# Attention and mixture of experts on eight cores: the second layer norm's mean folded into the key, query and value weights, its scale into later steps

## What was changed

For each group the `zc` step (two passes over 128x128, on VectorE for groups 0, 1 and 3 and on GpSimd for group 2) is gone. The transposes read `xs` itself. Once, GpSimd makes a centring matrix times the norm's weight (`cm`), TensorE multiplies it by the key, query and value weights (`wc`, 384 columns) and ScalarE copies the product out. The row scale goes to the copy of the values; in keys and queries it cancels in the root-mean-square norm, but for that norm's epsilon, which becomes a term for each row: five small GpSimd operations for each group, added in the second `rms` step, which is a `scalar_tensor_tensor` now. `SCHEDULE` is another one from its 51st entry on, banks included, and only its first differing entries are shown here.

```diff
-        "zc": "vvpv",
...
-takeq.1 choose.1 negm.1 exp.0 xn.4 exp.1 xn.5 xn.6 xn.7 select.0 scores.2@0 top.2 ...
+takeq.1 choose.1 cm.0 negm.1 exp.0 xn.4 exp.1 xn.5 xn.6 scores.2@5 takevo.0 xn.7 ...
...
-        def centre(eng, g):
-            eng.wait_ge(zroot_ready, g + 1)
-            for t in (2 * g, 2 * g + 1):
-                ins = eng.tensor_scalar(tmp[:, t, :], xs[:, t, :], mv[:, t, 0:1], zr[:, 1, t:t + 1], ALU.subtract, ALU.mult)
-            ins.then_inc(side_signal("zc", g), 1)
...
+                    def row_eps(to, of):
+                        return pool.tensor_scalar(to, of, RMS_EPS * (1.0 + RMS_EPS), RMS_EPS * RMS_EPS * LN_EPS, ALU.mult, ALU.add)
+                    pool.wait_ge(zroot_ready, n + 1)
+                    for a in range(2):
+                        row_eps(er[SLOT * a:SLOT * a + R, n, 2:3], mv[P - R:P, 2 * n, 1:2]).then_inc(er_ready, 1)
+                        row_eps(er[SLOT * a + R:SLOT * a + SLOT, n, 2:3], mv[0:R, 2 * n + 1, 1:2]).then_inc(er_ready, 1)
+                        pool.wait_ge(er_ready, 5 * n + 2 * a + 2)
+                    row_eps(er[:, n, 0:2], mv[:, 2 * n:2 * n + 2, 1]).then_inc(er_ready, 1)
+                elif what == "cm":
+                    pool.wait_ge(wa_in, 16)
+                    pool.wait_ge(const_ready, 1)
+                    pool.tensor_scalar(cm[:], ident[:], 1.0 / D, col[:, 3:4], ALU.subtract, ALU.mult).then_inc(cm_ready, 1)
...
-                    nc.scalar.activation(zTs[:, n % 2].rearrange("p (b q) -> p b q", b=2), bass.AP(b.tensor, b.offset, [list(b.ap[0]), [P - R, 2], [1, P + R]]),
-                                         ACT.Copy, scale=col[:, 3:4]).then_inc(zT_ready, 1)
+                    nc.scalar.copy(zTs[:, n % 2].rearrange("p (b q) -> p b q", b=2),
+                                   bass.AP(b.tensor, b.offset, [list(b.ap[0]), [P - R, 2], [1, P + R]])).then_inc(zT_ready, 1)
+                elif what == "takewc":
+                    act.wait_ge(wc_done, 1)
+                    nc.scalar.copy(wc[:], bank_of("wc", 0)[:, 0:3 * P]).then_inc(wc_ready, 1)
...
+                    act.wait_ge(zroot_ready, n + 1)
                     for h in range(2):
-                        ins = nc.scalar.copy(vg[:, 2 * n + h, :, 0:2 * HD], b[:, h * P:(h + 1) * P].rearrange("p (n d) -> p n d", n=PAIRS))
+                        ins = nc.scalar.activation(vg[:, 2 * n + h, :, 0:2 * HD], b[:, h * P:(h + 1) * P].rearrange("p (n d) -> p n d", n=PAIRS),
+                                                   ACT.Copy, scale=zr[:, 1, 2 * n + h:2 * n + h + 1])
...
-                        ins = v.tensor_scalar(val[:, g], val[:, g], 1.0 / HD, RMS_EPS, ALU.mult, ALU.add)
+                        dve.wait_ge(er_ready, 5 * (g + 1))
+                        v3 = val[:, g].rearrange("p (n h) -> p n h", n=3)
+                        ins = v.scalar_tensor_tensor(out=v3, in0=v3, scalar=1.0 / HD, in1=er[:, g].unsqueeze(2).to_broadcast([P, 3, H]),
+                                                     op0=ALU.mult, op1=ALU.add)
...
-                    wait_sides(pe, "zc", g)
+                    pe.wait_ge(x1_ready, 2 * g + 2)
                     for h in range(2):
-                        last = turn(bank[:, h * P:(h + 1) * P], tmp[:, 2 * g + h, :])
+                        last = turn(bank[:, h * P:(h + 1) * P], xs[:, 2 * g + h, :])
...
+                elif what == "wc":
+                    pe.wait_ge(cm_ready, 1)
+                    pe.wait_ge(wf_in, 32)
+                    mm(bank_of(what, n)[:, 0:3 * P], cm[:], w[:, W_COLS["wq"][0]:W_COLS["wv"][0] + P], start=True, stop=True).then_inc(wc_done, 1)
...
-                        last = mm(bank_of(what, n)[:, i * P:(i + 1) * P], zTs[:, g % 2, at:at + P], W(wn), start=True, stop=True)
+                        last = mm(bank_of(what, n)[:, i * P:(i + 1) * P], zTs[:, g % 2, at:at + P], wc[:, wn * P:(wn + 1) * P], start=True, stop=True)
```

More of the change, by code:

```diff
@@ L157 @@
 xn.2 takeX.0 xn.3 ln.4 q.0@2 ln.5 ln.6 xT.1@5 ln.7 takeq.0 agg.2 takefold.1 root.2 scores.0@2 takeX.1 scores.1@6 top.0 choose.0 q.1@1 top.1 negm.0 vo.0@3
-takeq.1 choose.1 negm.1 exp.0 xn.4 exp.1 xn.5 xn.6 xn.7 select.0 scores.2@0 top.2 select.1 takevo.0 xT.2@2 takeX.2 negm.2 scores.3@5 bias.0 choose.2 turn.0@1
-top.3 choose.3 turn.1@3 q.2@2 takeT.0 exp.2 av.0@7 takeT.1 rden.0 av.1@1 takeq.2 scores.4@3 negm.3 exp.3 select.2 rden.1 x1.0 x1.1 stats.0 select.3 stats.1
-turn.2@2 top.4 z.0 scores.5@5 negm.4 choose.4 takeT.2 av.2@7 turn.3@1 exp.4 zroot.0 top.5 scores.6@3 rden.2 zc.0 select.4 takeT.3 choose.5 negm.5 zT.0@0 exp.5
@@ L161 @@
[L161 to L180, removed]
@@ L181 @@
-out.4 down.6@1 down.7@4 out.5 out.6 out.7
+takeq.1 choose.1 cm.0 negm.1 exp.0 xn.4 exp.1 xn.5 xn.6 scores.2@5 takevo.0 xn.7 xT.2@1 scores.3@0 takeX.2 select.0 top.2 select.1 negm.2 choose.2 turn.0@3
+bias.0 turn.1@4 top.3 q.2@1 choose.3 negm.3 takeT.0 av.0@6 lower.0 takeT.1 exp.2 takeq.2 av.1@2 exp.3 rden.0 scores.4@4 select.2 rden.1 nqk.0 x1.0 scores.5@6
+x1.1 select.3 turn.2@0 stats.0 top.4 stats.1 choose.4 top.5 turn.3@3 wc.0@2 takeT.2 negm.4 av.2@0 choose.5 takeT.3 bias.1 negm.5 exp.4 exp.5 rden.2 av.3@3
@@ new lines @@
+takewc.0 zT.0@1 takez.0 select.4 x1.2 rden.3 scores.6@4 select.5 z.0 turn.4@6 x1.3 scores.7@0 stats.2 top.6 takeT.4 stats.3 choose.6 zroot.0 zT.1@3 negm.6
+kq.0@6 vo.1@7 exp.6 z.1 top.7 choose.7 takez.1 takekq.0 zroot.1 kq.1@5 rms.0 negm.7 takevo.1 turn.5@3 select.6 exp.7 takeT.5 v.0@6 av.4@7 rms.1 turn.6@1
+av.5@0 select.7 seed.0 takekq.1 rms.2 rden.4 takeT.6 turn.7@2 rms.3 x1.4 rms.4 rms.5 stats.4 rms.6 seed.1 takeV.0 kn.0 hi.0 rms.7 rden.5 rms.8 x1.5 rms.9
+av.6@4 stats.5 takeT.7 kn.1 zT.2@6 av.7@2 moreh.0 r1.0 mid.0 takez.2 z.2 hi.1 lo.0 r1.1 kq.2@3 mid.1 more.0 keyT.0@6 zroot.2 qT.0@5 rden.6 more.1 lo.1 moreh.1
@@ new lines @@
+takekq.2 x1.6 keyT.1@3 rden.7 takeK.0 stats.6 rms.10 rms.11 x1.7 takeQ.0 takeK.1 keyT.2@4 seed.2 takeK.2 keyT.3@0 takeK.3 stats.7 m.0@1 qT.1@5 z.3 rms.12
+zT.3@7 rms.13 rms.14 kn.2 takeQ.1 mr.0 m.1@5 v.1@3 hi.2 mr.1 v.2@2 m.2@0 m.3@5 r1.2 takez.3 kq.3@7 mr.2 zroot.3 takeV.1 moreh.2 mid.2 mr.3 takeV.2 m.4@0
+takekq.3 v.3@2 rms.15 more.2 takeV.3 most.0 lo.2 rms.16 qT2.0@3 most.1 takeQ2.0 seed.3 m.5@6 keyT.4@2 qT2.1@3 qT.2@5 mr.4 takeQ2.1 rms.17 takeK.4 s2.0@3
+idle.3@0 most.2 rms.18 takeQ.2 keyT.5@2 rms.19 kn.3 m.6@0 e2.0 mr.5 takeK.5 s2.1@6 s2.2@2 v2.0@5 hi.3 mr.6 most.3 r1.3 e2.1 e2.2 m.7@0 moreh.3 s2.3@6 v2.1
@@ new lines @@
+mid.3 qT2.2@2 mr.7 e2.3 lo.3 v2.2 more.3 takeQ2.2 v2.3 sums.0 qT2.3@2 m.8@6 qT.3@0 takeQ2.3 keyT.6@5 takeQ.3 m.9@0 mr.8 keyT.7@7 takeK.6 m.10@4 s2.4@2 most.4
+mr.9 takeK.7 e2.4 m.11@6 mr.10 s2.5@0 mr.11 e2.5 m.12@4 back.0@2 mr.12 s2.6@0 e2.6 v2.4@3 qT2.4@6 m.13@0 mr.13 inverse.0 s2.7@4 e2.7 takeQ2.4 v2.5 m.14@4
+most.5 qT2.5@6 v2.6 mr.14 takeQ2.5 v2.7 s2.8@6 m.15@0 sums.1 e2.8 s2.9@4 back.1@3 m.16@6 heads.0 e2.9 mr.15 v2.8@2 s2.10@0 mr.16 m.17@4 e2.10 most.6 v2.9
+mr.17 qT2.6@6 s2.11@0 y.0 takeQ2.6 s2.12@6 y.1 e2.11 m.18@4 v2.10 mr.18 v2.11 inverse.1 heads.1 e2.12 m.19@0 s2.13@4 mr.19 root.3 s2.14@6 aoT.0@3 e2.13 v2.12
@@ new lines @@
+s2.15@4 s2.16@0 e2.14 e2.15 v2.13 takeA.0 v2.14 e2.16 most.7 v2.15 s2.17@6 s2.18@4 sums.2 v2.16@0 e2.17 y.2 s2.19@1 qT2.7@6 e2.18 e2.19 takeQ2.7 proj.0@3
+s2.20@4 x2.0 s2.21@6 x2.1 v2.17 e2.20 root.4 v2.18 v2.19 s2.22@4 e2.21 x2.2 s2.23@1 s2.24@6 xfT.0@3 v2.20 v2.21 e2.22 e2.23 e2.24 v2.22 takeF.0 s2.25@4
+s2.26@1 e2.25 v2.23 v2.24 e2.26 s2.27@6 s2.28@4 gate.0@3 e2.27 e2.28 s2.29@1 logits.0 v2.25 base.0 v2.26 v2.27 v2.28 logits.1 logits.2 e2.29 logits.3 table.0
+v2.29 logits.4 win.0 back.2@7 win.1 sums.3 hb.0@6 win.2 back.3@4 inverse.2 heads.2 hb.1@2 hb.2@3 act.0 inverse.3 heads.3 gtanh.0 aoT.1@1 act.1 takeA.1 hb.3@7
@@ new lines @@
+act.2 act.3 weights.0 proj.1@1 weights.1 silu.0 hb.4@0 x2.3 x2.4 hb.5@6 weights.2 root.5 act.4 act.5 win.3 weights.3 x2.5 win.4 weights.4 base.1 hb.6@4
+xfT.1@0 takeF.1 weights.5 hb.7@7 glu.0 weights.6 act.6 hb.8@6 gate.1@5 act.7 logits.5 hb.9@4 logits.6 hb.10@1 logits.7 hb.11@0 weights.7 hb.12@3 act.8
+logits.8 logits.9 win.5 win.6 down.0@5 gtanh.1 act.9 weights.8 act.10 act.11 win.7 act.12 hb.13@2 down.1@0 weights.9 act.13 weights.10 win.8 weights.11
+hb.14@6 win.9 weights.12 silu.1 weights.13 out.0 glu.1 down.2@3 hb.15@7 down.3@1 weights.14 act.14 down.4@2 act.15 out.1 out.2 down.5@3 down.6@4 weights.15
@@ L182 @@
+weights.16 weights.17 out.3 down.7@6 out.4 out.5 out.6 out.7
 """
@@ L274, in build @@
         rden = sb("rden", [P, NT])
+        cm = sb("cm", [P, P])
+        wc = sb("wc", [P, 3 * P])
+        er = sb("er", [P, NG, 3])
         zTs = sb("zTs", [P, 2, 2 * (P + R)])
@@ L361, in build @@
         negm_ready = sem("negm_ready")
+        cm_ready = sem("cm_ready")
+        wc_done = sem("wc_done")
+        wc_ready = sem("wc_ready")
+        er_ready = sem("er_ready")
         zT_done = sem("zT_done")
@@ L632, in _ @@
                     clear_values(pool)
-                elif what == "zc":
-                    centre(pool, n)
```

(16 more changed lines are left out.)

## The computation

```python
x = x + attn_top8(_layernorm(x), Wq, bq, Wk, bk, Wv, bv, Wo, bo)
x = x + ffn(_layernorm(x), ...)

def _layernorm(x, axis=-1, eps=1e-05):
    m = jnp.mean(x, axis=axis, keepdims=True)
    v = jnp.var(x, axis=axis, keepdims=True)
    return (x - m) / jnp.sqrt(v + eps)

# in ffn: HEADS = 16, HD = 8, EPS = 1.1920929e-07
def _rms(x, w):
    return x * jax.lax.rsqrt(jnp.mean(x * x, axis=-1, keepdims=True) + EPS) * w
h = _rms(x, n1_w)
heads = lambda w_: (h @ w_.T).reshape(B, T, HEADS, HD).transpose(0, 2, 1, 3)
q = _rms(heads(wq), qn_w)
k = _rms(heads(wk), kn_w)
v = heads(wv)
# causal softmax(q k^T / sqrt(HD)) v, then wo, residual, norm, 4 experts weighted by their top 2
```

## Baseline

| what | value |
|---|---|
| time, median of 3 runs | 98.61 us (98.59 to 98.77) |
| the profiled execution | 98.89 us |
| span of its slowest core | 97.1 us (the cores lie between 96.4 and 97.1) |
| PE busy in the span | 89.3 us, 92% |
| VectorE (DVE) busy | 80.3 us, 83% |
| ScalarE (ACT) busy | 63.0 us, 65% |
| GpSimd (POOL) busy | 30.0 us, 31% |

### Its profile

The page is one execution under the profiler, slowest core; times in us unless marked ns, Lnnn a source line. Parts: engine busy times, 40 slices in busy tenths (PEclk is TensorE's granted clock), DMA queues, the critical chain, the costliest instruction groups (busy, mean ns, idle before and its releaser), DMA issues. The chain is left out here.

```text
span 97.1 us, 3255 instructions; the slowest of 8 cores (96.4 to 97.1 us)
## 1 busy us (share of the span) xinstructions
PE 89.3 (92%) x1266; PEld 67.1 (69%) x1266; DVE 80.3 (83%) x266; ACT 63.0 (65%) x140; POOL 30.0 (31%) x83
## 2 busy tenths in 40 slices
PE   5968999999989999998998898989999999999990
PEld 6865857748777999865664564444467778999990
DVE  6268999999999988979999999999995435589851
ACT  1515665337786888996889559377788998557310
POOL 6572463413240397446626410101022200200000
PEclk9999999999999999999999999999999999999999
DMA  0969997000000000000000000000000000000000
GB/s 1 282 117 337 299 255 252 14 0 7 7 0 0 24 0 10 1 10 7 0 0 7 0 7 0 0 7 0 0 7 7 0 7 3 0 0 7 3 27 27
DMA packets 2384, 4.19 MB, mean 43 GB/s; under 512 B 320, under 2 KB 1856, under 8 KB 2368
## 3 DMA queue, kind: packets, MB, share of 16 engines
q1 hardware_dynamic: 1936, 3.64, 12.8%
q10 hardware_dynamic: 432, 0.34, 1.4%
HBM read 3.72 MB, written 0.13 MB: 40 GB/s over the span
## 5 line engine op out<-in xcount | busy, mean ns | idle before, releaser
L862 DVE TENSOR_REDUCE mx<-ps 128x2 f32<-128x1024 f32 (+1 forms) x20 | 23.7, 1217 | 0.3
L738 ACT ACTIVATE pt<-ps 128x512 f32<-128x512 f32 (+3 forms) x30 | 18.9, 685 | 2.7 <-PE ps L1191 1.5
L1205 PE MATMUL ps<-pt,vg 128*32 128x128 f32 (+3 forms) x240 | 11.3, 301 | 0.0
L1108 PE MATMUL ps<-xT,qT 128*128 128x512 f32 (+3 forms) x24 | 9.3, 502 | 0.6 <-ACT qT L671 0.3
L1123 PE MATMUL ps<-vo,pselT 128*128 128x129 f32 x72 | 9.4, 279 | 0.3 <-ACT kq L705 0.3
L1123 PEld LDWEIGHTS ps<-vo,pselT 128*128 128x128 f32 x72 | 8.7, 191 | 1.4 <-ACT kq L705 0.5
L1176 PE MATMUL ps<-kst,qst 64*64 64x512 bf16 (+1 forms) x96 | 8.7, 359 | 0.6 <-ACT pt L738 0.2
L1191 PEld LDWEIGHTS ps<-qst,kst 64*128 64x128 bf16 x240 | 5.3, 94 | 5.6 <-DVE mx L862 2.0
L1191 PE MATMUL ps<-qst,kst 64*128 64x64 bf16 (+3 forms) x240 | 8.1, 196 | 0.8 <-DVE mx L862 0.4
L683 ACT ACTIVATE prob<-ps,negm 128x128 f32<-128x128 f32 (+7 forms) x8 | 5.8, 743 | 4.5 <-DVE repl L793 4.2
L762 ACT ACTIVATE hid<-ps 128x256 f32<-128x256 f32 (+1 forms) x12 | 4.4, 366 | 4.2 <-PE ps L1238 4.1
(11 more groups left out here) (175 smaller groups left out, 204.7 us busy)
## 6 DMA issues: line engine op xcount, KB each, us to landing
w<-in_wts SPq DMA_DIRECT2D x1, 1024.0 KB, 11.3
w<-in_wts SPq DMA_DIRECT2D x1, 962.0 KB, 8.0
xq<-in_xp SPq DMA_DIRECT2D x1, 640.0 KB, 5.2
xs<-in_x SPq DMA_DIRECT2D x2, 128.0 KB, 3.6
xs<-in_x SPq DMA_DIRECT2D x1, 256.0 KB, 5.8
cst<-in_place SPq DMA_DIRECT2D x1, 160.0 KB, 7.9
w<-in_wqkvo ACTq DMA_DIRECT2D x1, 132.0 KB, 3.7
w<-in_wqkvo ACTq DMA_DIRECT2D x1, 128.0 KB, 3.9
```

The source lines that it names most:

```text
L738: nc.scalar.activation(pt[:, n % NPT, :, :, 0:wdt], two("s2", n, 2 * CH).rearrange("p (a n q) -> p a n q", a=2, n=4)[:, :, :, 0:wdt], ACT. ...
L862: v.tensor_reduce(mx[:, g, p:p + pairs, part_].rearrange("p (i y) -> p y i", y=2), two("m", n, 2 * CH).rearrange("p (y i k) -> p y i k", y ...
L1108: last = mm(bank[:, 0:wdt], qT[:, n * P:(n + 1) * P], xT[:, k0:k0 + wdt], start=True, stop=not diag)
L1205: last = mm(bank[32 * i:32 * i + 32, :, at:at + half], vg[:, kb, 4 * quad + i, :], pt[:, n % NPT, :, i, 0:half], start=first, stop=final)
```

## Expected

VectorE was taken to set the pace, TensorE close behind. Passes removed, 2.05 us, less 0.2 for the norm steps, gave 1.85; about two thirds, 1.2 us, off 98.61 gave 97.4 us, range 96.3 to 98.6.

## Timing with the edit

The edit saved 1.3% of the run time.

The kernel takes 97.18 us (median of 9 runs, 97.05 to 97.97) where the one before takes 98.62 us (10 runs): 1.44 us less, a ratio of 0.987 with a 95% interval of 0.985 to 0.989. The profiled execution took 97.66 us. Its slowest core, number 0, has a span of 95.9 us and is 0.8 us behind core 1 at the first row maximum already (42.0 against 41.2 us). The other seven lie between 94.5 and 95.3 us (before: 96.4 to 97.1 us). So where a position in time matters, core 1 is compared with core 1: 96.6 us before, 95.1 us after.

A forecast was written before the change was run, and what follows sets the result against it.

The forecast's parts named there:

- six centring passes: On VectorE: removing six passes of 0.342 us each takes off 2.05 us in all.
- The factor of two thirds: VectorE and TensorE alternate as limit and late work is rearranged, so 1.2 us of VectorE's 1.85 us was counted.
- The second norm step: On VectorE: becomes a scalar_tensor_tensor of 0.242 us against 0.198, so four cost about 0.2 us more.
- The folded product: On TensorE: one float32 product in two passes of 384 columns, estimated at 0.8 us in all.
- The small GpSimd operations: On GpSimd: twenty, 3.8 us in all for 2.0 us removed, taken as hidden: busy a third, row term needed late.
- the weight of the order: Whole schedule: the new order rearranges late work too, one reason to count only about two thirds of 1.85 us.
- The forecast of the other side: Product and copy on TensorE's path, GpSimd steps delaying the norm step, idle time behind 70 us: about 99.0 us; slower 0.16.
- the five steps: On GpSimd, in the slower case: each group's five steps hold the norm step back about 1 us in some groups.
- The transposes that no longer wait: On TensorE: transposes no longer wait for statistics, root and centring; no size of their own was given.
- the cap: TensorE, 20 to 70 us: 2.96 us idle, 0.8 of it spent, so at most some 2.1 us can come off.

## Looking back

### Why the prediction was right, and what it left out

The forecast was 97.4 us, 1.2 us off; measured were 97.18 us and 1.44 us, inside the range of 96.3 to 98.6 us.

**The main cause: VectorE is relieved while it sets the pace, in an order that lets the relief through.** The change removes six centring passes from VectorE, of 0.342 us each. With those six passes put back into the new kernel, their result unread, it takes 98.36 us instead of 97.18: in the new order they are worth 1.18 us. With the fold in the order of before they are gone too, and the best of the kernels in that order took 98.56 us, 0.1 us less than the kernel before (98.66 us in the same set). So the 1.44 us belong to the fold and the new order together. VectorE's whole busy time on core 1 fell from 80.36 to 78.62 us, 1.74 us.

**The factor of two thirds was a guess, and its fit is in part luck.** The forecast took two thirds of 1.85 us, which is 1.2 us, since VectorE and TensorE alternate as limit. No row gave the factor. The passes put back cost about that share of their time, 1.18 us for 1.81 us of work; in the order of before the share was near nothing.

**The second norm step was charged too much.** It was given 0.2 us more in all, by a step of 0.242 us. It measures 0.207 us on average against 0.198 before, 0.04 us in four. What the sum did not have is a collision: one of four subtractions of VectorE now meets a GpSimd operation and takes 1.22 us, so that the four take 2.9 us where they took 2.2.

**The folded product was sized about right, from a mixed row.** 0.8 us was estimated, from passes of 128 and 512 columns at 0.275 and 0.502 us. The 0.502 us is a mean over four shapes; by shape the trace of the kernel before has 0.610 us for 512 columns, and for 384:

```profile
L1108 PE MATMUL ps<-xT,qT 128*128 128x384 f32 x4 | 1.6, 486 | 0.0
```

Four such passes are busy for 1.6 us in all, so two for about 0.8; the product measures 0.8 to 0.9 us. What the estimate missed is where it may stand. Some 2.4 us earlier in TensorE's order it waited up to 3.0 us for the weights, and in the kernel after one core still waits 0.69 us for them; that core was the slowest of the profiled execution.

**ScalarE had no term, and none was needed.** Each of the eight copies of the values now carries the row scale and takes 0.368 us instead of 0.268; each of the four copies of the transposed rows takes 0.420 us instead of 0.522; the copy of the folded weights takes 0.47 us. Its busy time on core 1 is 62.8 us where it was 63.0.

**The small GpSimd operations were taken as hidden, since GpSimd is busy a third of the time and the row term is needed late. In the new order they are hidden; the reason from the share does not hold.** With the operations replaced by one fill, the new kernel is no faster (97.77 us). But with the fold put into the order of before, the kernel takes 101.72 us, 3.1 us more than without any fold. Two things stood in the way. The folded product waited for the weights on some cores: the spans were 97.8 us on a core that did not wait and up to 100.0 us on those that did. And GpSimd runs in order, where five row operations took up to 2.1 us: a 0.19 us operation behind them held ScalarE for 2.18 us, and another of 0.20 us held VectorE for up to 1.39 us. With the row operations moved behind the first of the two and the folded product where it was, nothing was gained (101.36 to 103.93 us, and 0.3 us at most on a core that does not wait for the weights), as VectorE's wait for the second grew from 0.3 to 1.39 us; with the product late as well it took 100.04 us; with the second small operation put ahead too, 98.56 us. The last move alone is 1.5 us. How much of GpSimd is idle said nothing on this; which of its results come next did.

**The step of the prediction that missed is the weight of the order.** It took the order along as a detail that takes something off the gain. The runs show it as the condition of the gain: in the order of before the same fold costs 3.1 us, and level is the best that three moves made of it (98.56 us, ratio 0.998 to 1.001). There the six passes are gone too, and VectorE waits instead, on core 1 1.2 us for sums from TensorE, where it was 0.2 us before, and 0.7 us for ScalarE. The new order turns the same saving into 1.44 us. Which of its many moves does that is not told apart here. The forecast of the other side, "about 99.0 us", had the product on TensorE's path, which the old order shows; it had the five steps hold the norm step back, and what they held in the old order was the small operations behind them.

**The transposes that no longer wait were mentioned and given no term of the sum.** In the new order they are much more than a shorter chain: the first pair starts at 20.75 us, 3.1 us ahead of the row scale at 23.85 us. With the wait for the row scale put back, the new kernel takes 109.76 us. That is no price of the wait in the old kernel, whose order stands the transposes behind the scale anyway; there the same wait cost nothing that shows, 97.7 and 97.8 us on the cores that did not wait for the weights, against 97.8 us. It says that this order pays only with the fold. A kernel with the old centring in the new order was not run; its transposes would have this same wait and more, as the order has them ahead of the mean, the variance and the row scale that centring needs.

**How far it carried.** The forecast had TensorE's idle time as the cap, 2.96 us less 0.8. From 20 to 70 us of core 1 it fell from 2.94 to 2.16 us, so the cap was not reached. The first of the twenty row maxima starts 1.8 us earlier (41.2 against 43.0 us on core 1), the last 0.8 us, the end 1.5 us. The middle is smaller because VectorE got the third norm's statistics between the maxima, at 66.8 instead of 71.3 us, and what follows is shorter for it.

### What to carry to other kernels

When work moves to an engine that is mostly idle but runs in order, don't ask how busy it is; list what it owes others right behind the new work, and put that first. When a move of that kind gains nothing, look at a core that the other obstacles spare, before you say what hid it. A change of the algorithm and the order written for it are one change: judged in the old order, this one looked like a loss of 3.1 us, and three moves of a few entries took all of it back. When a pass is said to be worth its time, put it back with its result unread; that prices the engine's time, as long as the trace shows no idle time ahead of it.

### What the runs showed of the hardware

**Two engines that hold each other up.** A bf16 copy on VectorE (128x128) took 0.19 us beside GpSimd's 32x1 operations, and 0.69 us when it started 0.03 us behind a two-input operation of GpSimd of 0.67 us; it ended 0.05 us after that one. In the same kernels a subtraction on VectorE with two inputs in SBUF took 1.22 us beside such a GpSimd operation, and 0.56 us at 36.61 us, beside one of 128x2 only:

```profile
34.08 1.22 DVE L475 TENSOR_TENSOR kq<-kq,pad 128x384 f32<-128x384 f32 x1
...
34.03 0.85 POOL L466 TENSOR_TENSOR kq<-kq,inv 128x384 f32<-128x384 f32 x1 [5.76 <-DVE inv L857]
```

It goes the other way too. The five row operations of a group took 1.25 to 1.36 us in the new order. In the old one they took up to 2.1 us, as one of the five took 1.00 us instead of 0.19, while VectorE ran a two-input operation of 1.08 us beside it; a 0.19 us `negm` took 0.77 us beside such an operation of 0.82. The Trainium skill, page "SBUF — State Buffer", section "SBUF: two separate sides", calls the port pair that VectorE and GpSimd share "an exclusive lock, not a bandwidth split", held for a whole instruction by whichever starts first; on VectorE's side it names instructions in a two-port mode or with two SBUF inputs. The stretched rows of both engines agree. One row fits less well: in the kernel after, a GpSimd operation that started at 38.26 us while such copies ran until 38.47 us took its usual 0.68 us. That the collision, and not something else, costs the kernel without the row operations its 0.59 us is read from the two traces, the same on all eight cores; no run isolates it.

**Less work can be slower.** With 20 small GpSimd operations left out and one fill in their place, GpSimd's next operation starts 0.35 us earlier, into VectorE's copies, and the kernel takes 97.77 us instead of 97.18. In an order tuned this tightly a saving off the path is not free of effect.

**The clock after a stall.** With waits for the row scale of up to 2.9 us put into TensorE's stream on core 1, its granted clock fell from full to a mean of 0.79 between 22 and 30 us, and to 0.50, the lower of the two levels, from 26 to 28 us; ahead of it TensorE had been idle for 2.88 us. In the kernels before and after the clock stayed at full from 20 to 90 us. Part of the 12.6 us of that run is therefore clock: its cores with a mean clock of 0.98 over the span had 103.9 and 105.0 us, those with 0.95 had 107.5 to 107.8 us. How much is clock in all was not separated.
